# Decoder layer and BitNet stage in one block, with the first BitNet groups prepared inside the last decoder iterations

### What is the reference?

```python
x = x + tanh(g_xattn[0]) * L0_xattn(layernorm(x), ctx, mask, ...)
x = x + tanh(g_ffn[0])   * L0_ffn(layernorm(x), ...)              # mixture of experts
# decoder: x' = tgt + self-attention, layernorm; cross-attention to ctx, layernorm;
#          lin1, relu, lin2, layernorm
x = x + tanh(g_xattn[1]) * L1_xattn(layernorm(x), ctx, ...)
# BitNet
def act_quant(x):
    scale = 127.0 / clip(max(abs(x), axis=-1), 1e-05)
    return clip(round(x * scale), -128, 127) / scale
def L1_ffn(x, w1, conv_w, conv_b, w2):
    h = act_quant(x) @ weight_quant(w1).T         # 128 -> 512
    h = depthwise_conv1d(h, conv_w, conv_b)       # three taps along the tokens
    return act_quant(silu(h)) @ weight_quant(w2).T
x = x + tanh(g_ffn[1]) * L1_ffn(layernorm(x), ...)
```

### What was edited?

The barrier and the second block go. The BitNet functions move into the decoder's block, and their tiles take over buffers of the decoder: `dxn`, `za`, `zb`, `xq` lie in `yr`; `sl`, `hz` in `kbd`; `hq`, `hqT` in `vp`; the PSUM banks `psH`, `psQ`, `dpsT`, `dpsO` are `psS`, `psP`, `psO`, `bB` and `bC`. `bvb` moves into `y2`. Iteration 18 now holds the preparation of BitNet's groups 0 and 1, iteration 4 the zeroing of the pads, and the last steps of decoder group 15 stand inside BitNet's group 0. (`d_moments`, `d_apply` and `d_group` are the former `moments`, `apply` and `group` of BitNet.)

```diff
 # TensorE, iteration 18 (NG + 2)
+                        if k == NG + 2:
+                            x_transposes(0)
                         if on(k - 3):
                             t2(k - 3)
...
-                    for k in range(NG + 6):
+                    for k in range(NG + 4):
                         group(k)
+                    pe.wait_ge(prepv, 3)
+                    pe.wait_ge(wkl_ready, TAPS)
+                    pe.wait_ge(w2T_ready, 1)
+                    over_groups(pe, d_group, d_tail)
 # ScalarE
+                        if k == NG + 2:
+                            act.wait_ge(xr_ready, NG)
+                            d_apply(0, 0)
+                            scale_x(0)
                         if on(k - 3):
                             apply2(k - 3)
...
                             c_t2(k - 3)
+                        if k == NG + 2:
+                            second_weight_copy()
+                            x_upper(0, 0)
...
                             c_t1(k - 1)
+                        if k == NG + 2:
+                            d_apply(1, 1)
                         if on(k - 3):
                             c_lin1(k - 3, 2)
...
+                            if later(g, 1) is False and b == 1:
+                                apply3(NG - 1)
+                            silu(g, b)
...
+                    for k in range(NG + 3):
                         group(k)
+                    over_groups(act, d_group, d_tail)
 # GpSimd
+                        if k == NG + 2:
+                            fold_pool(pool, 0, 0, dln, lnD)
+                            fold_pool(pool, 1, 1, dln, lnD)
...
+                        if k == 4:
+                            pads()
...
+                        if nxt2 is not None:
+                            fold_pool(pool, nxt2, slot, dln, lnD)
+                        if later(g, 1) is False:
+                            last(NG - 1)
...
+                    for k in range(NG + 4):
                         group(k)
+                    over_groups(pool, d_group, lambda: None)
 # VectorE
+                        if k == NG + 2:
+                            v.wait_ge(x_ready, NG - 3)
+                            d_moments(0, 0)
+                            d_moments(1, 1)
                         if on(k - 2):
                             biggest(k - 2, 1)
                         if on(k - 3):
                             normalise(k - 3)
...
+                        if k == NG + 2:
+                            x_max(0)
+                            token_scale(0)
...
                             second_sum(k - 3)
                             moments2(k - 3)
+                        if k == NG + 2:
+                            quantise(0)
...
+                            if later(g, 1) is False and b == 3:
+                                add_x(NG - 1)
+                                v.wait_ge(x_ready, NG)
...
-                    for k in range(NG + 6):
-                        group(k)
-        end_phase()
+                    for k in range(NG + 3):
+                        group(k)
+                    add_x(NG - 2)
+                    x_lower(0, 0)
+                    x_max(1)
+                    third_sum(NG - 1)
+                    moments3(NG - 1)
+                    over_groups(v, d_group, d_tail)
```

More of the change, by code:

```diff
@@ L1818, in flamingo_gated @@
             m1t = sb(st, "c_m1t", [P, D])
-            bvb = sb(st, "c_bvb", [P, 2, P])
             y1b = sb(st, "c_y1b", [P, D])
@@ L1849, in flamingo_gated @@
             y2 = sb(st, "c_y2", [P, GB, D])
+            bvb = y2[:, 0:2, :]
             n2 = sb(st, "c_n2", [P, GB, D])
@@ L1907, in flamingo_gated @@
             got = [sem("c_routed_even"), sem("c_routed_odd")]
+            TQ_LAG = 2
+            O_LAG = 3
+            dxn, za, zb, xq = (yr[:, i // 2, i % 2, :, :] for i in range(4))
+            am = sb(st, "d_am", [P, GB])
+            asc = sb(st, "d_asc", [P, GB])
+            ais = sb(st, "d_ais", [P, GB])
+            xh = sb(st, "d_xh", [P, 2, GB, P + 2], F32R)
+            xl = sb(st, "d_xl", [P, 2, GB, P + 2], F32R)
+            sl, hz = (kbd[:, i, :, :].rearrange("p b k -> p (b k)")[:, 0:GB * HW].rearrange("p (b k) -> p b k", b=GB)
+                      for i in range(2))
@@ new lines, in flamingo_gated @@
+            hq, hqT = (vp[:, i, :, :, :, :].rearrange("p b k c d -> p (b k c d)")[:, 0:GB * HW // 2].bitcast(BF16)
+                       for i in range(2))
+            hq = hq.rearrange("p (b k) -> p b k", b=GB)
+            hqT = hqT.rearrange("p (b c k) -> p b c k", b=GB, c=HC)
+            hm = sb(st, "d_hm", [P, GB])
+            hs = sb(st, "d_hs", [P, 2, GB])
+            hsc = sb(st, "d_hsc", [P, GB])
+            hf = sb(st, "d_hf", [P, GB])
+            dln = fold_tiles(st, "lnD")
+            dpsT = psO
@@ new lines, in flamingo_gated @@
+            psH = [psS[:, b, :] for b in range(2)]
+            psQ = [psP[:, b, :].bitcast(BF16) for b in range(2)]
+            dpsO = [bB, bC]
+            d_padded = sem("d_padded")
+            lnD = fold_sems("d_ln")
+            dnormed = lnD[-1]
+            za_ready = sem("d_x_scaled")
+            am_ready = sem("d_x_max")
+            ais_ready = sem("d_x_inverse_scale")
+            asc_ready = sem("d_x_scale")
+            zb_ready = sem("d_x_clipped")
+            xq_ready = sem("d_xq_ready")
@@ new lines, in flamingo_gated @@
+            xT_done = sem("d_xT_done")
+            xh_ready = sem("d_xh_ready")
+            xl_ready = sem("d_xl_ready")
+            h_done = sem("d_hidden_done")
+            sl_ready = sem("d_silu_ready")
+            hm_ready = sem("d_hidden_max")
+            hs_ready = sem("d_hidden_inverse_scale")
+            hsc_ready = sem("d_hidden_scale")
+            hf_ready = sem("d_hidden_factor")
+            hz_ready = sem("d_hidden_scaled")
+            hq_ready = sem("d_hidden_rounded")
+            tq_done = sem("d_hiddenT_done")
@@ new lines, in flamingo_gated, with over_groups, work @@
+            tq_ready = sem("d_hiddenT_ready")
+            o_done = sem("d_out_done")
+            dx_ready = sem("d_x_ready")
+            def over_groups(eng, d_group, d_tail):
+                def work(p, ahead):
+                    after = None if ahead is None else 2 * ahead
+                    d_group(2 * p, 0, 2 * p + 1, after)
+                    d_group(2 * p + 1, 1, after, None if ahead is None else after + 1)
+                over_pairs(eng, PAIRS, lambda p: None, work, peeled=2)
+                d_tail()
@@ L1909, in flamingo_gated, with before @@
+            def before(step, g, slot, b, lag):
+                if b >= lag:
+                    step(g, slot, b - lag)
+                elif later(g, 1):
+                    step(g - 1, 1 - slot, b - lag + GB)
             L1_PLACE = {0: 1, 1: 2, 2: 3, 3: 4}
@@ L1946, in _, with store @@
                         spread_values(g)
+                    def store(g):
+                        sp.wait_ge(dx_ready, g + 1)
+                        sp.dma_start(out[bass.ds(g * GB, GB), :, :].rearrange("b s d -> s b d"),
+                                     X[:, bass.ds(g * GB, GB), :]).then_inc(out_stored, 16)
+                    with sp.Fori(0, NG) as g:
+                        store(g)
+                    sp.wait_ge(out_stored, 16 * NG)
                 @block.tensor
@@ L2173, in group, with x_transposes, hidden @@
                             inverse_T(k - 2)
-                    for k in range(NG + 6):
+                    def x_transposes(g):
+                        pe.wait_ge(xq_ready, g + 1)
+                        if later(g, 1):
+                            pe.wait_ge(xl_ready, g)
+                        for b in range(GB):
+                            i = pe.transpose(dpsT[:, b * P:(b + 1) * P], xq[:, b, :], ident[:, :])
+                        i.then_inc(xT_done, 1)
+                    def hidden(g, b, slot):
+                        if b == 0:
+                            pe.wait_ge(xh_ready, g + 1)
+                            pe.wait_ge(xl_ready, g + 1)
+                        if b >= 2 or later(g, 1):
+                            pe.wait_ge(sl_ready, GB * g + b - 1)
+                        pe.matmul(psH[b % 2][:, :], ones_bf[:, :], cb[:, :], start=True, stop=False)
+                        for k in range(TAPS):
+                            h, lo = xh[:, slot, b, k:k + P], xl[:, slot, b, k:k + P]
+                            pe.matmul(psH[b % 2][:, :], lo, wkh[:, k, :], start=False, stop=False)
+                            pe.matmul(psH[b % 2][:, :], h, wkl[:, k, :], start=False, stop=False)
+                            i = pe.matmul(psH[b % 2][:, :], h, wkh[:, k, :], start=False, stop=(k == TAPS - 1))
+                        i.then_inc(h_done, 1)
@@ new lines, in hidden_transposes @@
+                    def hidden_transposes(g, slot, b):
+                        n = GB * g + b
+                        pe.wait_ge(hq_ready, n + 1)
```

(138 more changed lines are left out.)

207 lines of the change are left out of this document (removed).

### What did one profiled run look like?

The page is one execution under the profiler, slowest core; times in us unless marked ns, Lnnn a source line. Parts: engine busy times, 40 slices in busy tenths (PEclk is TensorE's granted clock), DMA queues, the critical chain, the costliest instruction groups (busy, mean ns, idle before and its releaser), DMA issues. The chain is left out here.

```text
span 1182.7 us, 23071 instructions
## 1 busy us (share of the span) xinstructions
PE 995.8 (84%) x6273; PEld 746.8 (63%) x6273; DVE 936.7 (79%) x3077; ACT 788.6 (67%) x1702; POOL 596.0 (50%) x686
## 2 busy tenths in 40 slices
PE   5886788888689999924899999999999829999997
PEld 3665667676467888722567666766666527677765
DVE  4996798888667888767898998899888348888885
ACT  3664778666367777713676777777777438888876
POOL 2221587878624444365678888888874321111110
PEclk9998799999789999966899999999999859999999
DMA  3446423222568888621112211122110000000000
GB/s 103 133 125 144 138 81 91 83 89 82 191 191 261 278 281 282 218 60 32 36 35 37 38 37 35 35 39 40 33 29 4 1 1 10 26 20 18 18 27 28
DMA packets 129706, 100.79 MB, mean 85 GB/s; under 512 B 64600, under 2 KB 107392, under 8 KB 129616
## 3 DMA queue, kind: packets, MB, share of 16 engines
q1 hardware_dynamic: 115664, 57.31, 17.7%
q0 software_dynamic: 13952, 42.42, 12.1%
HBM read 43.57 MB, written 30.56 MB: 63 GB/s over the span
## 5 line engine op out<-in xcount | busy, mean ns | idle before, releaser
L2334 POOL DMA_INDIRECT c_yr<-routed_out,homes x128 | 134.9, 1054 | 40.9 <-issue 38.5
L1417 POOL DMA_INDIRECT routed_rows<-b_xnw,b_slots x128 | 125.4, 980 | 46.9 <-issue 35.8
L321 ACT ACTIVATE c_n<-c_y,c_ln_shift,c_ln_rstd 128x128 f32<-128x128 f32 x192 | 79.1, 488 | 46.0 <-POOL c_ln_shift L314 46.0
L1444 POOL TENSOR_TENSOR b_hl<-b_hf,b_hh 128x512 fp32r<-128x512 f32 x40 | 51.6, 1290 | 87.6 <-ACT b_hh L1349 87.6
L312 POOL TENSOR_TENSOR c_ln_rstd<-c_ln_vareps,half_neg 128x4 f32<-128x4 f32 x64 | 67.4, 1053 | 48.5 <-DVE c_ln_vareps L305 48.0
L2776 PE MATMUL d_psH<-d_wkh,d_xl 128*128 128x512 f32 x192 | 89.1, 464 | 0.0
L267 POOL TENSOR_TENSOR lnD_vareps<-lnD_var,eps_tile 128x4 f32<-128x4 f32 x16 | 5.9, 369 | 160.1 <-DVE lnD_var L257 160.1
L2777 PE MATMUL d_psH<-d_wkl,d_xh 128*128 128x512 f32 x192 | 76.6, 399 | 0.0
L2778 PE MATMUL d_psH<-d_wkh,d_xh 128*128 128x512 f32 x192 | 76.5, 398 | 0.0
L2838 ACT ACTIVATE d_hz<-d_sl,d_big,d_hsc 128x512 f32<-128x512 f32 x64 | 51.9, 812 | 25.8 <-DVE d_hsc L2958 25.8
L2098 PE MATMUL c_bA<-c_l2T,c_hT 128*128 128x128 f32 x512 | 62.2, 275 | 0.0
(11 more groups left out here) (397 smaller groups left out, 3295.4 us busy)
## 6 DMA issues: line engine op xcount, KB each, us to landing
b_wc<-b_we POOLq DMA_DIRECT2D x40, 624.0 KB, 4.0
b_xnw<-routed_rows SPq DMA_DIRECT2D x40, 258.0 KB, 3.9
routed_out<-b_yw SPq DMA_DIRECT2D x40, 256.0 KB, 2.6
X<-in_x SPq DMA_DIRECT2D x16, 256.0 KB, 2.9
out_x<-X SPq DMA_DIRECT2D x16, 256.0 KB, 2.3
ctxs<-in_ctx SPq DMA_DIRECT2D x16, 154.0 KB
mski<-in_mask_BxS_if SPq DMA_DIRECT2D x16, 154.0 KB, 3.9
ctxv<-in_ctx SPq DMA_DIRECT2D x16, 154.0 KB
```

Of the source, the lines that this page charges most:

```text
L321: i = act.activation(dst(b), src(b), ACT.Identity, bias=shift_t[:, slot, b:b + 1], scale=rstd_t[:, slot, b:b + 1])
L1417: pool.indirect_dma_start(out=xs, out_offset=bass.IndirectOffsetOnAxis(ap=slots[:, c, g * GB + b:g * GB + b + 1], axis=0), in_=xnw[:, g % ...
L2334: pool.indirect_dma_start(out=yr[:, g % 2, c, b, :], out_offset=None, in_=ys, in_offset=bass.IndirectOffsetOnAxis(ap=homes[:, c, g * GB + ...
```

### How long did it take before?

| what | value |
|---|---|
| median of 3 runs | 1186.91 us (1185.28 to 1187.0) |
| profiled execution: its own time, span | 1184.37 us, 1182.7 us |
| TensorE matmul busy (PE) | 995.8 us, 84% of the span |
| VectorE (DVE), ScalarE (ACT), GpSimd (POOL) busy | 936.7 us, 788.6 us, 596.0 us |
| PE busy between 880 and 1000 us, in the tenths of the page's 40 slices | from 9 down to 8, 2, then 9 |
| granted TensorE clock in those slices | 0.9, 0.9, 0.5, then 0.9 and more |

### What did the forecast say?

Nothing was taken as throughput-bound, but one chain crossing all engines: 20 us from the earlier start, about 2 from the clock, about 2 back for the tail, 0 to 1 for pads, about 20 less: 1167 us, between 1162 and 1174.

### Did it help?

The kernel now needs 1.8% less time.

| kernel | median | lowest to highest | runs |
|---|---|---|---|
| before | 1186.95 us | 1185.28 to 1187.03 | 4 |
| changed | 1165.92 us | 1164.09 to 1167.49 | 4 |

The ratio is 0.9824, with a 95% interval of 0.9809 to 0.9839: about 21 us less, faster beyond doubt. The profiled execution of the changed kernel took 1164.77 us and spans 1163.1 us.

The account below looks back on a forecast made before the run.

Parts of the forecast that it names:

- 20 us earlier start: Between decoder and BitNet: with last layer norm, barrier and preparation off the chain, hidden matmuls start near 948, not 968.3: 20 us gained.
- there is room in iteration 18: Decoder iteration 18: preparation fits idle VectorE (4.55 us) and TensorE (2 us), costing 0.4 us plus 0.5 to 1 for ScalarE's norm.
- 2 us from the clock, 2 us back for the tail: BitNet's first hidden matmuls: leaving half clock gains about 2 us; group 15's last norm and product between silus give about 2 back.
- merged buffers slow the steady loop: BitNet's 16 groups of 13.4 us: 1.5 us more each would eat the 20 us, about 1191 us; slower by over 0.2%: 0.04.
- The zeroing of the pads: Decoder iteration 4: zeroing the pads there costs 0 to 1 us.

### Why was the prediction right?

**The main cause.** The kernel gained because the first hidden matmul of BitNet starts 21.25 us earlier, counted from the decoder's last lin2 matmuls (26.66 us before, 5.41 us after), and everything from there on takes as long as before (214.4 and 214.6 us). That is the measured 21 us of the medians; the two profiled executions differ by 19.6 us, since lin2 itself starts 1.5 us later in the changed one. Three pieces make it up: the barrier that is gone, the preparation moved up into iteration 18, and the end of decoder group 15 moved down into BitNet's group 0. With both moves undone and only the barrier gone, the start came 24.92 us after lin2, so the barrier is worth 1.7 us. Putting the preparation alone back behind the decoder made the start 11.1 us later, and finishing decoder group 15 alone before the first hidden matmul made it 7.9 us later. Together that is 20.7 of the 21.25 us; undone at once the two moves cost 19.5 us, 0.5 more than one by one, which no run explains further. The barrier, the first thing that the change removes, is the smallest piece.

**The step "20 us earlier start" was right.** The prediction worked it out from rows: what still stands before the first hidden matmul is the lower part of the values, behind the addition to X of group 14, behind GpSimd's product. The trace after shows just this: the product ends at 947.06, the addition starts at 947.10, the lower part at 947.70, the matmul at 948.53; about 948 was forecast. One reading beside it was off: VectorE was said to be busy for a third at most of the 22.9 us before the first hidden matmul; it was busy for 9.56 us of them, 42%, since the window that was read covers only 5 us. The forecast doesn't rest on it.

**The step "there is room in iteration 18" was right; its price isn't resolved.** A delay of 0.9 to 1.4 us was forecast for the preparation there. Between group 12's addition to X and the last lin2 matmuls the changed kernel took 0.3 us longer than the kernel before (25.28 and 24.98 us). But that stretch took between 24.5 and 26.8 us in the other traces in which the clock fell there too, with the preparation in it or not, so neither 0.3 nor 1.4 us is shown. That there is room is: the added norm on ScalarE ran from 940.05 to 941.69 us, while the lin1 matmuls, at a granted clock of 0.68 between 930 and 940 us, ended only at 941.73.

**The step "2 us from the clock, 2 us back for the tail" was right in both sizes, though the changed kernel's trace shows neither.** The prediction gave no working for either 2 us, so that both came out this close was in part luck. From its first hidden matmul to that of group 1, group 0 took 14.38 us before and 14.28 us after, as if nothing had happened. With additional matmuls that kept TensorE busy through the hole of the kernel before, its group 0 took 12.39 us: the half clock had cost 2.0 us. With group 15's third sum, norm, product and addition left out of the changed kernel, group 0 took 12.41 us: the tail costs 1.9 us. Two effects of the same size and opposite sign hide each other. With the preparation put back behind the decoder a kernel had both, and its group 0 took 17.33 us. The tail's way is ScalarE's norm of 1.63 us between two silus, then GpSimd's product beside VectorE's quantising; TensorE waits 3.49 us at the end of it and 0.98 us without the tail.

**The rival "merged buffers slow the steady loop" didn't come about.** From the first hidden matmul of group 1 to the end it took 200.0 us before and 200.3 us after; the kernel before with the additional matmuls, on its old buffers, took 200.4 us.

**The zeroing of the pads**, priced at 0 to 1 us, can't be told from the scatter: between the start of the decoder and its first product on GpSimd, which brackets it, the trace has 111.9 us before and 112.2 us after, and the kernel before with additional matmuls, which doesn't zero them there, has 112.2 us as well.

### What carries over to other kernels?

Where one stage drains into another, count the hole from the last matmul of the one to the first of the other, and ask of each piece in it which data it really waits for: here 11 us of preparation needed only groups that had been ready for long, 8 us belonged to a group that the next stage wanted last, and the barrier itself was under 2 us. Put the pieces that are early into idle time further up, and let the late ones run beside the next stage, but look at the engine that both share: a norm of 1.6 us between two silus came back as a wait of TensorE. A total that doesn't change can hide two effects; undo them one at a time.

### What did the runs show of the hardware?

VectorE was held up by GpSimd's product where both ran together. Timeline of the changed kernel, first beside the product, then two rows of the same operations with GpSimd idle:

```profile
957.34 1.33 POOL L2589 TENSOR_TENSOR c_o<-c_o,c_b 128x512 f32<-128x512 f32 x1
957.58 1.76 DVE L2941 TENSOR_SCALAR c_yr<-c_yr,d_ais 128x128 f32<-128x128 f32 x4
...
970.42 0.41 DVE L2935 TENSOR_SCALAR c_yr<-c_yr 128x512 f32<-128x512 f32 x1
970.86 0.87 DVE L2941 TENSOR_SCALAR c_yr<-c_yr,d_ais 128x128 f32<-128x128 f32 x4
```

The four scalings of `xq` take 1.76 us beside the product and 0.87 us alone; 0.9 us of TensorE's 3.49 us wait is this. A narrower window of the timeline splits off the first of the four:

```profile
957.58 1.18 DVE L2941 TENSOR_SCALAR c_yr<-c_yr,d_ais 128x128 f32<-128x128 f32 x1
```

It took 1.18 us instead of 0.28 and ended at 958.76, just behind the product's end at 958.67; the other three took their usual time. A smaller case, also from the timeline of the changed kernel, shows the same:

```profile
926.62 1.27 POOL L2589 TENSOR_TENSOR c_o<-c_o,c_b 128x512 f32<-128x512 f32 x1
926.63 0.69 DVE L2923 TENSOR_REDUCE d_am<-c_yr 128x4 f32<-128x512 f32 x1 [0.77 <-ACT c_yr L278]
927.36 0.56 DVE L2928 TENSOR_SCALAR d_ais<-d_am 128x4 f32<-128x4 f32 x1
```

The scaling of four values per partition, 0.16 us elsewhere, took 0.56 us and ended at 927.92, just behind the product's end at 927.89: it looks held until the product is done. Not every operation is: the largest values (0.69 us, the usual time) were taken beside the same product without delay. The Trainium skill, page "SBUF — State Buffer", section "SBUF: two separate sides", says that certain VectorE operations and GpSimd's share a pair of ports under an exclusive lock, and that whichever starts first gets the pair for its whole instruction while the other fully blocks. These rows agree.

The clock did not answer alike to waits of like length. Ahead of the decoder's last lin1 matmuls, behind the same matmuls, TensorE waited 1.98 and then 1.27 us in the kernel with only the barrier gone, and the granted clock stayed at 1.00 between 930 and 940 us. In the kernel with the preparation late it waited 1.98 and 1.07 us there, and the clock fell to half (0.66 over the same window). In the changed kernel it waited 3.49 us inside group 0, after full clock since 941 us, and the matmuls behind the wait kept the full clock (1.00 between 960 and 963 us). What decided isn't shown.
